# Gather indices of a graph kernel: columns of single words, or rows turned by TensorE

### Which function is being tuned?

```python
def _transformer_conv(x, edge_index, edge_attr, Wq, bq, Wk, bk, Wv, bv, We, Wskip, bskip, Wbeta):
    n = x.shape[0]
    src, dst = (edge_index[0], edge_index[1])
    q = (x @ Wq.T + bq).reshape(n, HEADS, C)
    k = (x @ Wk.T + bk).reshape(n, HEADS, C)
    v = (x @ Wv.T + bv).reshape(n, HEADS, C)
    e = (edge_attr @ We.T).reshape(-1, HEADS, C)
    k_e = k[src] + e
    v_e = v[src] + e
    alpha = jnp.sum(q[dst] * k_e, axis=-1) / np.sqrt(C)
    ...                                   # softmax over the edges of each dst
    out = jax.ops.segment_sum(v_e * alpha[..., None], dst, num_segments=n)
    ...
x = x + gnn(layernorm(x), edge_index, edge_attr, ...)   # attention, gate, layernorm, GELU MLP, layernorm
x = x + ffn(layernorm(x), ...)                          # shared MLP and 2 of 4 experts per node
```

### What was edited?

SyncE loads the two runs of each group as two rows, each on one partition of a tile `srows` of 16 rows, which holds a whole block. VectorE converts it to floats (`rows_out`), TensorE turns it with three transposes into columns 320 to 367 of the PSUM tile `pM` (`turn_rows`), and ScalarE copies these to `idxf` (`idx_out`), from which VectorE makes the gather indices as before. The first block's rows are handled ahead of the loop. Inside the loop, the tile is converted in the third group, turned in the fourth, and loaded again over four groups. Gather indices are made four groups ahead.

```diff
-                srci = [sbt(s2, f"srci{i}", [P, 2 * KB], I32) for i in range(GB)]
+                srows = sbt(s2, "srows", [2 * GB, KB * P], I32)
+                srowsf = sbt(s2, "srowsf", [2 * GB, KB * P])
+                idxf = sbt(s2, "idxf", [P, KB, 2 * GB])
...
-                IDX, F3N, AHEAD = 32, 64, 6
+                ROWN, F3N, AHEAD, TURN = 32 * GB, 64, 4, 3
...
-                            sp.dma_start(s[:, 0:KB], src_t[bass.ds(oa, KB * P)].rearrange("(t p) -> p t", p=P)).then_inc(done, 16)
-                            sp.dma_start(s[:, KB:2 * KB], src_d[bass.ds(ob, KB * P)].rearrange("(t p) -> p t", p=P)).then_inc(done, 16)
+                        def load_rows(oa, ob, j):
+
+                            for o, v in enumerate((src_t[bass.ds(oa, KB * P)], src_d[bass.ds(ob, KB * P)])):
+                                sp.dma_start(srows[2 * j + o:2 * j + o + 1, :], v.rearrange("(a n) -> a n", a=1)).then_inc(rows_landed, 16)
...
-                                    k += 2 * (AHEAD - 2)
-                                    load_indices(at[k], at[k + 1], j + AHEAD)
+                                    if TURN <= j < TURN + HB:
+                                        if j == TURN:
+                                            sp.wait_ge(rows_read, it + 2)
+                                            sp.sem_inc(load_turns, 1)
+                                        i = 2 * (j - TURN)
+                                        ra = starts(b * (2 * GB) + (4 * GB + 2 * i), 4)
+                                        for r in range(2):
+                                            load_rows(ra[2 * r], ra[2 * r + 1], i + r)
...
                         ch = Chain(dve, "dve2")
+                        def rows_out(value):
+
+                            dve.wait_ge(rows_landed, value)
+                            dve.tensor_copy(srowsf[:, :], srows[:, :]).then_inc(rows_read, 1)
+
+                        rows_out(ROWN)
                         dve.sem_inc(slot_free, SLOTS)
...
-                            dve.wait_ge(idx_landed[j], value)
+                            dve.wait_ge(idxf_ready, value)
...
+                                    if j == TURN - 1:
+                                        rows_out(it * ROWN + 2 * ROWN)
                                     maximum((j + 1) % GB, it * GB + (j + 2))
...
+                        def idx_out(value):
+
+                            act.wait_ge(turned, value)
+                            act.activation(idxf[:, :, :].rearrange("p t x -> p (t x)"), pM[:, T * DE:T * DE + KB * 2 * GB], ACT.Copy
+                                           ).then_inc(idxf_ready, 1)
...
+                                    if j == TURN:
+                                        act.wait_ge(idx_ready, it * GB + GB)
+                                        act.wait_ge(ea_filled, it * GB + (j + 2))
+                                        idx_out(it + 2)
                                     ea_out((j + 1) % SLOTS, it * GB + (j + 2))
...
+                        def turn_rows():
+
+                            for t in range(KB):
+                                m = pe.transpose(pM[:, T * DE + t * 2 * GB:T * DE + (t + 1) * 2 * GB], srowsf[:, t * P:(t + 1) * P],
+                                                 ident[0:2 * GB, 0:2 * GB])
+                            m.then_inc(turned, 1)
...
+                                    if j == TURN + 1:
+                                        pe.wait_ge(idxf_ready, it + 2)
...
+                                    if j == TURN:
+                                        pe.wait_ge(rows_read, it + 2)
-                                    if j in (1, 2, 5):
+                                    if j in (1, 2, TURN, 5):
                                         pe.sem_inc(ea_turns, 1)
+                                    if j == TURN:
+                                        turn_rows()
                                     ea_rows((j + 1) % SLOTS)
```

More of the change, by code:

```diff
@@ L132, in build @@
         passes = sbt(top, "passes", [1, 1], I32)
-        offs = sbt(top, "offs", [1, NO + 2 * GB], I32)
+        offs = sbt(top, "offs", [1, NO + 4 * GB], I32)
         consts_ready = sem("consts_ready")
@@ L512, in build @@
                 qh_ready = [sem(f"qh_ready{i}") for i in range(2)]
-                idx_landed = [sem(f"idx_landed{i}") for i in range(GB)]
+                rows_landed, rows_read, turned, idxf_ready = sem("rows_landed"), sem("rows_read"), sem("turned"), sem("idxf_ready")
                 f3_landed = [sem(f"f3_landed{i}") for i in range(SLOTS)]
                 gathered = [sem(f"gathered{i}") for i in range(SLOTS)]
-                IDX, F3N, AHEAD = 32, 64, 6
+                ROWN, F3N, AHEAD, TURN = 32 * GB, 64, 4, 3
                 slot_free, idx_ready = sem("slot_free"), sem("idx_ready")
@@ L543, in _ @@
                         src_t = src_d[HP:]
-                        def load_indices(oa, ob, j):
-                            s, done = srci[j % GB], idx_landed[j % GB]
-                            sp.dma_start(s[:, 0:KB], src_t[bass.ds(oa, KB * P)].rearrange("(t p) -> p t", p=P)).then_inc(done, 16)
-                            sp.dma_start(s[:, KB:2 * KB], src_d[bass.ds(ob, KB * P)].rearrange("(t p) -> p t", p=P)).then_inc(done, 16)
+                        def load_rows(oa, ob, j):
+                            for o, v in enumerate((src_t[bass.ds(oa, KB * P)], src_d[bass.ds(ob, KB * P)])):
+                                sp.dma_start(srows[2 * j + o:2 * j + o + 1, :], v.rearrange("(a n) -> a n", a=1)).then_inc(rows_landed, 16)
                         def load_edges(oa, ob, j):
@@ L568, in starts @@
                             return at
-                        at = starts(0, 2 * AHEAD)
-                        for j in range(AHEAD):
-                            load_indices(at[2 * j], at[2 * j + 1], j)
+                        for h in range(0, GB, HB):
+                            at = starts(2 * h, 2 * HB)
+                            for j in range(HB):
+                                load_rows(at[2 * j], at[2 * j + 1], h + j)
+                        at = starts(0, 4)
                         for i in range(2):
@@ L577, in _ @@
                             load_edges(at[2 * j], at[2 * j + 1], j)
+                        sp.wait_ge(rows_read, 1)
+                        for h in range(0, GB, HB):
+                            at = starts(2 * GB + 2 * h, 2 * HB)
+                            for j in range(HB):
+                                load_rows(at[2 * j], at[2 * j + 1], h + j)
                         longest, loop = long_loop(sp)
@@ L586, in _ @@
                                     if j % HB == 0:
-                                        at = starts(b * (2 * GB) + 2 * (j + 2), 2 * (HB + AHEAD - 2))
+                                        at = starts(b * (2 * GB) + 2 * (j + 2), 2 * HB)
                                         sp.wait_ge(qh_ready[j // HB], it * KD + KD)
@@ L595, in _ @@
                                     load_edges(at[k], at[k + 1], j + 2)
-                                    k += 2 * (AHEAD - 2)
-                                    load_indices(at[k], at[k + 1], j + AHEAD)
+                                    if TURN <= j < TURN + HB:
[6 more added lines that the diff above has]
+                                            load_rows(ra[2 * r], ra[2 * r + 1], i + r)
                             done = sp.snap(ps * NB + NB)
-                            sp.wait_ge(idx_landed[AHEAD - 1], done * IDX + IDX)
+                            sp.wait_ge(rows_landed, done * ROWN + 2 * ROWN)
                             sp.sem_inc(load_turns, 1)
@@ L651, in _ @@
                         ch.step(dve.memset(nM[:, :, :], FLOOR))
-                        ch.step(dve.tensor_scalar(offs[:, NO:NO + 2 * GB], offs[:, 0:2 * GB], float(OW), float(E), ALU.add, ALU.min))
+                        ch.step(dve.tensor_scalar(offs[:, NO:NO + 4 * GB], offs[:, 0:4 * GB], float(OW), float(E), ALU.add, ALU.min))
                         ch.step(dve.tensor_scalar(lenb[:, NO:NO + 2 * GB], lenb[:, 0:2 * GB], -OW * SKIP, None, ALU.add))
@@ L657, in join_indices @@
                         def join_indices(j, first, value):
-                            dve.wait_ge(idx_landed[j], value)
+                            dve.wait_ge(idxf_ready, value)
                             for o in range(2):
                                 w = slice(o * KB, (o + 1) * KB)
-                                dve.scalar_tensor_tensor(out=srcg[j][:, w], in0=posb[:, w], scalar=lenb[:, first(o)], in1=srci[j][:, w],
+                                dve.scalar_tensor_tensor(out=srcg[j][:, w], in0=posb[:, w], scalar=lenb[:, first(o)], in1=idxf[:, :, 2 * j + o],
                                                          op0=ALU.subtract, op1=ALU.max).then_inc(cut, 1)
@@ L668, in _ @@
                         cuts = [0, 0]
-                        for j in range(AHEAD - 1):
```

(17 more changed lines are left out.)

### What did one profiled run look like?

How to read it: one execution, slowest core, us unless ns; L and a number is a source line. 1 busy time by engine, 2 the same in 40 slices (tenths; PEclk the granted TensorE clock), 3 DMA queues, 4 the chain that set the end, 5 groups by cost and what they waited for, 6 DMA issues and landing times. The chain is left out here.

```text
span 4271.4 us, 80245 instructions
## 1 busy us (share of the span) xinstructions
PE 3782.2 (89%) x22982; PEld 2400.1 (56%) x22982; DVE 1976.3 (46%) x5574; ACT 1666.5 (39%) x3644; POOL 2042.9 (48%) x2094
## 2 busy tenths in 40 slices
PE   6789999999999999999999999999587787877878
PEld 3356666666666666666666666666354454544545
DVE  5434444444444444444444444444444544445444
ACT  2134444444444444444444444444233232332323
POOL 3067777777777777777777777777000000000000
PEclk9889999999999999999999999999778688786877
DMA  6467677767777777777777777776200000000000
GB/s 190 154 172 187 183 187 186 184 183 186 185 186 185 185 190 187 185 185 187 191 183 184 186 184 189 185 187 152 74 18 9 17 17 17 17 9 17 17 9 9
DMA packets 637484, 572.22 MB, mean 134 GB/s; under 512 B 430198, under 2 KB 523703, under 8 KB 637412
## 3 DMA queue, kind: packets, MB, share of 16 engines
q0 software_dynamic: 159520, 429.57, 34.3%
q1 hardware_dynamic: 477908, 142.10, 16.0%
HBM read 632.99 MB, written 33.05 MB: 156 GB/s over the span
## 5 line engine op out<-in xcount | busy, mean ns | idle before, releaser
L610 POOL DMA_INDIRECT F<-kv_rows,srcg x1970 | 1994.1, 1012 | 843.0 <-issue 564.4
L688 DVE COPY PT<-pPT 128x384 f32<-128x384 f32 x393 | 219.4, 558 | 1165.8 <-PE pPT L878 1151.9
L885 PE MATMUL pZ<-F,PT 128*64 128x320 f32 x4704 | 744.5, 435 | 0.0
L858 PE MATMUL ring<-ident,F 128*128 128x128 f32 x3940 | 605.7, 285 | 120.4 <-ACT FT L790 112.0
L858 PEld LDWEIGHTS ring<-ident,F 128*128 128x128 f32 x3940 | 420.0, 141 | 406.5 <-ACT FT L790 204.0
L790 ACT ACTIVATE FT<-ring 128x512 f32<-128x512 f32 (+1 forms) x1182 | 578.9, 525 | 73.0 <-PE ring L858 10.1
L796 ACT ACTIVATE Pw<-pS,nMn 128x384 f32<-128x384 f32 x393 | 226.6, 577 | 955.6 <-DVE nMn L683 955.6
L1132 POOL DMA_DIRECT2D out_dram<-accb x6 | 5.8, 961 | 1075.8 <-DVEq L1297 1075.8
L867 PE MATMUL pS<-FT,qh 128*64 128x320 f32 x3144 | 512.0, 447 | 1.4 <-issue 0.9
L885 PEld LDWEIGHTS pZ<-F,PT 128*64 128x64 f32 x4704 | 366.9, 136 | 255.2 <-issue 1.7
L682 DVE TENSOR_REDUCE nmx<-pS 128x1 f32<-128x384 f32 x393 | 219.2, 558 | 201.7 <-PE pS L871 200.2
(11 more groups left out here) (211 smaller groups left out, 4516.4 us busy)
## 6 DMA issues: line engine op xcount, KB each, us to landing
F<-in_edge_attrT SPq DMA_DIRECT2D x788, 80.0 KB
F<-kv_rows,srcg POOLq DMA_INDIRECT x1970
F<-in_dst SPq DMA_DIRECT2D x788, 20.0 KB
srci<-src_front SPq DMA_DIRECT2D x796, 1.5 KB, 3.5
kv_rows<-kvs SPq DMA_DIRECT2D x7, 1792.0 KB, 6.7
qb<-q_cols SPq DMA_DIRECT2D x100, 64.0 KB, 3.0
U<-in_x SPq DMA_DIRECT2D x7, 896.0 KB, 10.9
xn_rows<-xs SPq DMA_DIRECT2D x7, 896.0 KB, 6.7
```

What stands on the lines that cost most here:

```text
L610: pool.indirect_dma_start(out=F[s][:, t, 0:KV], out_offset=None, in_=kv_d, in_offset=bass.IndirectOffsetOnAxis(ap=srcg[j % GB][:, col:col ...
L688: dve.tensor_copy(PT[:, :, :], pPT[:, 0:SW].rearrange("p (t r) -> p t r", r=P)).then_inc(pt_emptied, 1)
L858: m = pe.transpose(ring[n % 2][:, k * w + (t - t0) * P:k * w + (t - t0 + 1) * P], F[j][:, t, k * P:(k + 1) * P], ident[:, :])
L885: m = pe.matmul(pZ[rows, 0:ZW], PT[:, t, rows], F[s][:, o * TO + t, D:FP], start=(t == 0), stop=(t == KB - 1))
```

### What were the times without the change?

| what | value |
|---|---|
| measured time | 4272.42 us (4272.15 to 4272.73) |
| profiled execution | 4273.08 us, span 4271.4 us |
| stage 2 | from about 192 to about 3005 us of the span |
| TensorE busy, 2000 to 2800 us | 767.46 us of 800, granted clock 1.00 |
| GpSimd busy, same stretch | 575.38 us |
| VectorE / ScalarE busy, same stretch | 365.52 / 354.93 us |
| DMA engines' busy share, same stretch | 0.71 |
| packets of the hardware queue (SyncE's) | 477908 of 637484 in all |
| VectorE's conversion of 16 x 640 words (L676) | 544 ns |

### What did the forecast say?

TensorE was taken to bound the edge stage. To 4272.4 us were added 15 us for the loop and 13 us for the start, 4300 us; possible overlap of small transposes made 4298 us likeliest, range 4286 to 4308.

### Did it help?

Change in run time: +0.5%.

The changed kernel takes 4294.39 us against 4272.09 us before: 22.3 us more, a ratio of 1.005 with a 95% interval of 1.004 to 1.0061. The profiled execution took 4296.21 us, with a span of 4294.5 us against 4271.4, so 23.1 us more. One of its nine executions took 10237.28 us, for a reason that no trace shows; the ratio leaves it out, and the other eight took 4288.29 to 4295.58 us.

A forecast was written before the change was run, and what follows sets the result against it.

The forecast's parts named there:

- the start: Start of the edge stage: VectorE waits for all sixteen row loads before its memsets, so they begin 13 us late, once.
- the loop: Edge stage blocks: three added transposes on TensorE (0.25 us) and added waits (0.05 us), 0.3 us in each of 49 blocks, 15 us.
- The 2 us that were taken off the sum of 4300: Whole time: some small transposes might overlap with their neighbours, so the likeliest case was put at 4298 us.
- the 0.05 us in it for waits: Each block of the loop, on TensorE: the added waits cost 0.05 us beside 0.25 us for three transposes.
- the time of the last landing: Start: sixteen loads end at about 203 us; with landing and conversion, the memsets begin near 205.5 us.
- The 2.0 us: Start: time for the last row load to land, the shortest seen, added after the loads end at about 203 us.
- The removed packets are off the path: Edge stage: no engine waits for an index load, so removing the one-word packets gives back nothing that is seen.
- The way to a faster kernel that was named: Edge stage: 384 one-word packets per group stretch TensorE's steps; 0.1 us back in 392 groups, 39 us, 4261 us; faster: chance 0.05.
- ScalarE's copy and VectorE's conversion in the loop are hidden: Loop: ScalarE's copy of 48 columns and VectorE's conversion of 16 rows (under 544 ns) fall into idle time.

### Why was the prediction right?

The forecast was 4298 us in a range of 4286 to 4308, and 4294.39 us was measured. Two added costs explain it: three more transposes per block on TensorE, the engine that was already full, and a later start of the edge stage. The removed transfers, the visible aim of the change, gave nothing. The mechanism was right; of the terms, the start was a good third too large, and the loop was right in size for the work it named, with a little given back beside it. The 2 us that were taken off the sum of 4300, because small transposes might overlap with their neighbours, had no ground: the three transposes cost their full 0.3 us. Part of the closeness is luck, as 1.7 us arose in a place that the sum did not have (last point).

- **Main cause, the loop: TensorE is the bound, and it was given three more transposes per block.** Predicted were 0.3 us in each of 49 blocks, 15 us; the blocks grew from 56.30 to 56.55 us, 12.3 us in all. With the transposes and ScalarE's copy left out of the loop, and all waits kept, a block took 56.26 us and the whole kernel 4278.7 us; with the transposes doubled, 56.73 us and 4304.6 us. The turn itself costs 0.30 us (56.555 - 56.258), the predicted size, though the 0.05 us in it for waits were misplaced: the group with the turn went from 6.81 back to 6.53 us with every wait in place, so the waits are free. The rest of the change gives back 0.05 us per block, which the sum did not have and no run explains.
- **Second cause, the start: VectorE waits for all row loads before its memsets.** Predicted were 13 us, measured 9.5: the first memset moved from 192.47 to 201.95 us and the first gather from 210.86 to 220.35. The step at fault is the time of the last landing, put at about 205: the spacing of the one-word loads, 0.59 us each, was carried over to loads of one row each. Sixteen of these were issued in 7.91 us, 0.49 each, they began 0.8 us sooner, and the conversion began 1.03 us after the last issue ended (192.65 + 7.91 = 200.56, to 201.59), not 2.0 us. The 2.0 us is also counted from the start of an issue and was added to the end of one; from the start of the last row load, at 200.33, to the conversion it was 1.26 us. That this order is the cause, and not the longer way of the indices, was shown by moving the conversion behind the four large memsets: the first gather ran at 210.92 us, as before. That kernel took 4285.42 us in the median, with single times from 4272.2 to 4287.6.
- **The removed packets are off the path.** This held. Without any index loads in the loop, the old kernel took 4270.77 us beside 4273.02 for the unchanged one, no difference that can be measured (ratio 0.9986 to 1.0005), and its blocks took 56.32 us against 56.30. The way to a faster kernel that was named, one-word packets stretching TensorE's steps unseen, is not there in these runs. The Trainium skill, "Perfetto Trace Analysis", section "DMA Optimizations", names larger transfers as the primary step where HBM utilization is high and the kernel is DMA-bound. The trace agrees that this edge stage is not bound so: the DMA engines were busy 0.71 of the time before and 0.67 after and moved 186 and 185 GB/s, and TensorE's only idle time of note, 22.6 and 22.1 us in 556, was ScalarE's doing both times.
- **ScalarE's copy and VectorE's conversion in the loop are hidden.** This held too. The conversion takes 0.42 us each, and the groups of a block other than the turned one kept their 6.53 to 8.56 us. In the turned group TensorE takes 1.43 us from the edge rows' transposes to the next scores, with ScalarE's copy and without it.
- The spans of the profiled executions differ by 1.7 us more behind the edge stage. From the last writing of `Utmp`, the edge stage's last sum, to the end it was 1265.6 us in the kernel before and 1263.7 in the one without index loads, but 1267.3 in the changed kernel and 1267.7 to 1268.4 in its three variants, all with the same code there. The two kinds do not overlap, so whether the 1.7 us is scatter or comes of the change stays open. The granted clock of that part averages 0.78 in all six, so it does not settle it.

### What carries over to other kernels?

Count what waits for a transfer before making it cheaper: halving the number of packets was worth nothing here, where TensorE was the bound and waited for none of them, and moving even 0.3 us of work per block to TensorE cost it in full, times the 49 blocks. A wait placed first in an engine's queue holds back everything behind it, related or not; put it behind the work that needs nothing of it (here the first gather came 9.4 us sooner by moving one line).

### What did the runs show that was not expected?

TensorE's clock rose at different times in the first block, and that moves everything behind it by some microseconds. The stretches from 230 to 240 and from 240 to 250 us (busy us of each engine, then granted clock, DMA share and GB/s), for the kernel before, the changed one, and the one with the late conversion:

```profile
230.00:240.00 10.00, 8.28 (x34) 3.82 (x32) 2.98 (x9) 1.00 (x3) 5.23 (x6) 0.50 0.52 148
240.00:250.00 10.00, 9.75 (x69) 6.25 (x67) 4.95 (x16) 3.69 (x9) 5.12 (x5) 0.90 0.44 107
```

```profile
230.00:240.00 10.00, 6.11 (x25) 4.25 (x27) 0.00 (x0) 3.01 (x6) 7.79 (x8) 0.50 0.59 171
240.00:250.00 10.00, 7.71 (x38) 3.75 (x36) 3.80 (x12) 1.67 (x5) 4.99 (x5) 0.67 0.50 140
```

```profile
230.00:240.00 10.00, 7.25 (x51) 3.98 (x51) 4.41 (x14) 2.55 (x8) 5.58 (x6) 0.94 0.52 149
240.00:250.00 10.00, 9.50 (x74) 6.46 (x72) 3.75 (x11) 4.38 (x10) 6.11 (x6) 1.00 0.46 129
```

With the late conversion the first gather ran at the same time as before. But read in steps of 1 us, the clock went from 0.50 (1.2 GHz) to 1.00 (2.4 GHz) near 231 us instead of at 242, and the first block's `Utmp` came at 246.4 us, 2.9 ahead of the kernel before. TensorE had not been busier ahead of the rise: 4.93 us of the ten before 230, against 5.99 in the kernel before. In the changed kernel the clock was at 1.00 from about 241 to 244, then at 0.50 again until 251; with the turn left out of the loop it rose at 239 and stayed. From the first gather to the first writing of `Utmp` (in the first block's second group) the six kernels took 34.5 to 38.4 us. So up to 4 us of a difference at the start are no evidence about the change, and the steady blocks, which agree within 0.02 us where the loop is the same, are the better measure.

Executions of one and the same kernel can differ by more: those with the late conversion lie in two groups some 12 us apart, the quicker at the higher mean granted clock (0.932). No trace of a quicker one was kept, so it is not shown where they gain it.

The small transposes themselves were a second surprise: the first three of 16x128 words put off what follows by 0.28 us, three more by only 0.19 us.
